# Half maxima joined with one operand in PSUM, own columns in two pairs of banks made ahead, two batches on each engine at every lag

**Profile.** The page is one execution under the profiler, slowest core; times in us unless marked ns, Lnnn a source line. Parts: engine busy times, 40 slices in busy tenths (PEclk is TensorE's granted clock), DMA queues, the critical chain, the costliest instruction groups (busy, mean ns, idle before and its releaser), DMA issues. The chain is left out here.

```text
span 1614.7 us, 20937 instructions
## 1 busy us (share of the span) xinstructions
PE 1150.8 (71%) x7974; PEld 461.8 (29%) x7974; DVE 1269.7 (79%) x1385; ACT 1160.1 (72%) x865; POOL 1224.1 (76%) x606
## 2 busy tenths in 40 slices
PE   6787764876587578738864975697576679666398
PEld 3232100321132123203310321132023457332175
DVE  6577779979887988798788979887994564599744
ACT  2778996998898699869987996998693304433244
POOL 6989997999799889988997999899882101465410
PEclk8899976998799889978996988899797889877699
DMA  2233620351144114312611341143135000000001
GB/s 76 47 68 57 140 58 20 66 112 35 26 87 92 35 35 103 80 26 54 147 41 26 67 110 30 36 90 84 36 74 111 15 8 1 0 1 0 1 0 53
DMA packets 191604, 86.76 MB, mean 54 GB/s; under 512 B 177552, under 2 KB 178576, under 8 KB 188688
## 3 DMA queue, kind: packets, MB, share of 16 engines
q1 hardware_dynamic: 191504, 85.42, 23.8%
HBM read 45.26 MB, written 40.11 MB: 53 GB/s over the span
## 5 line engine op out<-in xcount | busy, mean ns | idle before, releaser
L735 POOL TENSOR_TENSOR diff<-table 128x976 f32<-128x976 f32 (+22 forms) x512 | 1104.0, 2216 | 91.2 <-PE psum L511 78.9
L587 ACT ACTIVATE diff<-diff,posb 128x1952 f32<-128x1952 f32 (+15 forms) x512 | 946.3, 1910 | 139.1 <-DVE diff L693 94.7
L511 PE MATMUL psum<-diff,outw 128*32 128x512 f32 (+15 forms) x4096 | 588.4, 655 | 181.3 <-ACT diff L587 180.6
L693 DVE TENSOR_TENSOR diff<-table,psum 128x976 f32<-128x976 f32 (+22 forms) x512 | 540.0, 1074 | 57.1 <-PE psum L511 29.8
L511 PEld LDWEIGHTS psum<-diff,outw 128*32 128x32 f32 x4096 | 86.0, 114 | 402.3 <-ACT diff L587 370.9
L311 POOL TENSOR_TENSOR diff<-diff,weights 128x4 f32<-128x4 f32 x28 | 33.2, 1190 | 195.6 <-DVE diff L306 195.6
L437 PE MATMUL psum<-weights,band 128*128 128x128 f32 x512 | 134.8, 357 | 26.0 <-DVE side L641 24.7
L437 PEld LDWEIGHTS psum<-weights,band 128*128 128x128 f32 x512 | 95.9, 238 | 199.1 <-issue 138.7
L508 PE MATMUL psum<-mask_rows,mask_sel 4*128 4x64 bf16 x128 | 26.1, 204 | 147.3 <-ACT diff L587 147.1
L620 DVE TENSOR_TENSOR psum<-stat 128x64 f32<-128x64 f32 x7 | 98.5, 14068 | 0.2
L602 DVE COPY stage<-psum 128x512 f32<-128x512 f32 x128 | 87.6, 684 | 14.0 <-PE psum L511 13.9
(11 more groups left out here) (120 smaller groups left out, 1175.1 us busy)
## 6 DMA issues: line engine op xcount, KB each, us to landing
logit_scratch<-stage SPq DMA_DIRECT2D x512, 64.0 KB, 2.0
band<-logit_scratch SPq DMA_DIRECT2D x64, 256.0 KB, 5.1
table<-logit_scratch SPq DMA_DIRECT2D x32, 192.0 KB, 3.9
value_scratch<-side SPq DMA_DIRECT2D x64, 64.0 KB, 2.0
residual<-logit_scratch SPq DMA_DIRECT2D x16, 256.0 KB, 4.7
value<-value_scratch SPq DMA_DIRECT2D x8, 512.0 KB, 3.8
xn<-logit_scratch SPq DMA_DIRECT2D x16, 256.0 KB, 4.8
residual<-xT SPq DMA_DIRECT2D x2, 1024.0 KB, 7.7
```

Source lines behind the costliest of these rows:

```text
L511: mm = pe.matmul(logit_ps[32 * b:32 * b + 32, q % 2, t0:], outw[:, d, :], diff[:, (SLOTS * u + s) % RING, b, t0:], start=False, stop=(d == ...
L587: act.activation(v, v, ACT.Gelu, bias=posb[:, s:s + 1]).then_inc(gelu_done, 1)
L693: dve.tensor_tensor(diff[:, n % RING, 0:nb, t0:], table[:, u % 2, 0:nb, PAD + t0 - s:TP - s], own_ps[:, 0:nb, t0:], ALU.subtract).then_inc ...
L735: pool.tensor_tensor(diff[:, n % RING, nb:, t0:], table[:, u % 2, nb:, PAD + t0 - s:TP - s], table[:, u % 2, nb:, PAD + t0:], ALU.subtract ...
```

**Timings so far.**

| | before |
|---|---|
| median of 3 executions | 1612.8 us (1611.46 to 1615.14) |
| the profiled execution: time / span | 1616.47 us / 1614.7 us |
| busy in the span: TensorE, VectorE, ScalarE, GpSimd | 1150.8, 1269.7, 1160.1, 1224.1 us |
| subtraction on GpSimd (L735), x512 | 1104.0 us, mean 2216 ns |
| Gelu on ScalarE (L587), x512 | 946.3 us, mean 1910 ns; idle before 139.1 us |
| subtraction on VectorE (L693), x512 | 540.0 us, mean 1074 ns |
| join of the half maxima on VectorE (L620), x7 | 98.5 us, mean 14068 ns |

**Reference program.**

```python
disp = (x @ W_disp.T).reshape(Bx, Tx, NH, BD).transpose(0, 2, 1, 3)
disp_win = jnp.pad(disp, pad)[:, :, idx, :]                # 64 lags back
strain = disp_win - disp[:, :, :, None, :]
fused = strain @ strain_fused_w.T + strain_fused_b
bond_feats, damage_feats = (fused[..., :BD], fused[..., BD:])
bond_logits = (gelu(bond_feats + pos_feat) @ bond_out_w.T)[..., 0]
damage = jax.nn.sigmoid((gelu(damage_feats) @ damage_out_w.T)[..., 0] + damage_out_b)
logits = bond_logits - damage * 10.0
weights = jax.nn.softmax(jnp.where(cmask, logits, -jnp.inf), axis=-1)   # over the 64 lags
out = jnp.einsum('bhtw,bhtwd->bhtd', weights, val_win)
```

**Modification.** Four things change. VectorE and GpSimd take two batches each at every lag of every unit. The low half maxima are written to PSUM (to SBUF for the last unit), so the join reads one operand from SBUF and one from PSUM. A unit's own columns lie in a pair of PSUM banks that alternates with the unit's number; TensorE makes them at slots 56 and 58 of the unit before, where it had made them at slot 60 after VectorE's last read of the unit before. The fills of the table and the results of the damage tanh use the same pairs, in place of a bank of their own. Some tanh, join and maximum slots move by one to three.

```diff
-TANH, COMBINE = (8, 9, 12, 13, 16, 18, 21, 22), (13, 14, 16, 18, 22, 23, 25, 27)
-MAXIMUM, SHIFT, EXPONENT, TOTAL = (19, 21, 29, 31), (33, 34, 35, 37), 38, (43, 45, 47, 49)
+TANH, COMBINE = (8, 9, 13, 14, 17, 18, 21, 22), (16, 17, 19, 20, 23, 24, 26, 28)
+MAXIMUM, SHIFT, EXPONENT, TOTAL = (21, 22, 29, 31), (33, 34, 35, 37), 38, (43, 45, 47, 49)
...
-FILL, FILL_OUT, OWN = (40, 44, 48, 52), (45, 49, 53, 57), 60
-VECTOR_BATCHES = [1 if s in (13, 14, 15, 17, 18, 19, 43, 44, 49, 53, 59) else 2 for s in range(SLOTS)]
-FIRST_BATCHES, OWN_BATCHES = 2, 2
+FILL, FILL_OUT, OWN = (40, 44, 48, 52), (45, 49, 53, 57), (56, 58)
+VECTOR_BATCHES = 2
...
-        own_ps = psum[:, 0:OWN_BATCHES, :]
-        spare_ps = psum[:, 3, :]
+
+        own_ps = [psum[:, 2 * k:2 * k + VECTOR_BATCHES, :] for k in range(2)]
...
-    def damage_tanh(k):
-        return psum[:, BU // 2 + k % 2, :]
+    def damage_tanh(v, k):
+        return own_ps[v % 2][:, k % 2, :]
...
+    def low_maxima(v):
+        return stat[:, 3, :] if v == LAST_UNIT else turn_ps[:, 1, W:2 * W]
...
-                columns(spare_ps, u, b).then_inc(filled, 1)
-
-            def own(u):
-                pe.wait_ge(diff_by_vector, SLOTS * u)
-                for b in range(OWN_BATCHES):
-                    columns(own_ps[:, b, :], u, b).then_inc(own_ready, 1)
+                columns(own_ps[u % 2][:, 1, :], u, b).then_inc(filled, 1)
+
+            def own(u, b):
+                pe.wait_ge(late.scaled, B - BU)
+                if u >= 2:
+                    pe.wait_ge(combined, PIECES * (u - 1))
+                if b:
+                    pe.wait_ge(table_ready, BU * (u + 1))
+                columns(own_ps[u % 2][:, b, :], u, b).then_inc(own_ready, 1)
...
-                if k == 1 and 0 < v < LAST_UNIT:
-
-                    act.wait_ge(table_ready, BU * (v + 2))
-                act.activation(damage_tanh(k), damage(v, k), ACT.Tanh, bias=half_db[:, :],
+                if k < 2:
+
+                    act.wait_ge(diff_by_vector, SLOTS * (v + 1))
+                act.activation(damage_tanh(v, k), damage(v, k), ACT.Tanh, bias=half_db[:, :],
...
-                dve.tensor_reduce(stat[:, 2 + n // 2, i], t[:, :, i].rearrange("p w i -> p i w"), AX_X,
-                                  ALU.max).then_inc(maxed, 1)
+                dve.tensor_reduce((stat[:, 2, :] if n < 2 else low_maxima(v))[:, i],
+                                  t[:, :, i].rearrange("p w i -> p i w"), AX_X, ALU.max).then_inc(maxed, 1)
                 if n == 3:
                     dve.wait_ge(maxed, 4 * (v + 1))
-                    dve.tensor_tensor(maxima(v), stat[:, 2, :], stat[:, 3, :], ALU.max).then_inc(max_ready, 1)
+                    dve.tensor_tensor(maxima(v), stat[:, 2, :], low_maxima(v), ALU.max).then_inc(max_ready, 1)
...
-                    n, t0, nb = SLOTS * u + s, s // LQ * LQ, VECTOR_BATCHES[s] if u else FIRST_BATCHES
+                    n, t0, nb = SLOTS * u + s, s // LQ * LQ, VECTOR_BATCHES
                     if s == 0:
                         dve.wait_ge(table_ready, BU * (u + 1))
                         if u:
-                            dve.wait_ge(own_ready, OWN_BATCHES * u)
+                            dve.wait_ge(own_ready, VECTOR_BATCHES * u)
                     if n >= RING:
                         dve.wait_ge(reduced, n - RING + 1)
                     dve.tensor_tensor(diff[:, n % RING, 0:nb, t0:], table[:, u % 2, 0:nb, PAD + t0 - s:TP - s],
-                                      own_ps[:, 0:nb, t0:], ALU.subtract).then_inc(diff_by_vector, 1)
+                                      own_ps[u % 2][:, :, t0:], ALU.subtract).then_inc(diff_by_vector, 1)
...
```

More of the change, by code:

```diff
@@ L339, in attention @@
         m[k] for k in ("stage", "attn", "comb", "cproj_u", "posb", "outw", "shares"))
-    own_ps, spare_ps, logit_ps, turn_ps, side, bandT, wpart, stat, psum = (
-        m[k] for k in ("own_ps", "spare_ps", "logit_ps", "turn_ps", "side", "bandT", "wpart", "stat", "psum"))
+    own_ps, logit_ps, turn_ps, side, bandT, wpart, stat, psum = (
+        m[k] for k in ("own_ps", "logit_ps", "turn_ps", "side", "bandT", "wpart", "stat", "psum"))
     s_x_late, s_load_late, gate_pass = m["s_x_late"], m["s_load_late"], m["gate_pass"]
@@ L516, in produce @@
                         fill(u + 1, FILL.index(s))
-                    if s == OWN and u < LAST_UNIT:
-                        own(u + 1)
+                    if s in OWN and u < LAST_UNIT:
+                        own(u + 1, OWN.index(s))
                     if u == 0:
@@ L608, in combine @@
                 t = flat(wpart[:, rows(k), :])
-                dve.scalar_tensor_tensor(t, damage_tanh(k), -5.0, t, ALU.mult, ALU.add).then_inc(combined, 1)
+                dve.scalar_tensor_tensor(t, damage_tanh(v, k), -5.0, t, ALU.mult, ALU.add).then_inc(combined, 1)
             def maximum(v, n):
@@ L663, in fill_out @@
                     dve.wait_ge(tanh_done, PIECES * (u - 1))
-                dve.tensor_copy(table[:, u % 2, b, PAD:], spare_ps).then_inc(table_ready, 1)
+                dve.tensor_copy(table[:, u % 2, b, PAD:], own_ps[u % 2][:, 1, :]).then_inc(table_ready, 1)
             def put_values(g):
@@ L799, in softmax @@
                     if v >= HG:
-                        sp.wait_ge(own_ready, OWN_BATCHES * (HG - 1))
+                        sp.wait_ge(own_ready, VECTOR_BATCHES * (HG - 1))
                     read_damage(v, 0)
```

**Effect.** Change in run time: -3.1%.

The changed kernel takes 1562.27 us (median of 4 executions, 1558.7 to 1564.31), the kernel before beside it 1612.13 us: a ratio of 0.9689, 95% interval 0.9662 to 0.9716. It is faster by 50 us, not by the 112 us forecast. The profiled execution took 1558.7 us, its span is 1556.9 us. Lines of the changed kernel have other numbers than those of before: the subtractions are L740 (GpSimd) and L698 (VectorE), the Gelu L592, the join L625.

The account below looks back on a forecast made before the run. The prediction took ScalarE and GpSimd, both near 128.5 us a unit, as the bound and put a unit at 133 us: 16 us less in seven units, 112 us, so 1612.8 - 112 = 1501 us, range 1480 to 1540.

Parts of the forecast that it names:

- the 112 us forecast: Whole kernel: 16 us less in each of the seven units that carry a softmax, from 1612.8 to 1501 us.
- The join holds VectorE: Join of half maxima, 64 elements: holds VectorE 13.65 us, ScalarE idles 11.18; expected well under a microsecond after the change.
- The rival story: Join still waits for GpSimd, VectorE holds up the ring, its added work costs 42 us: 1655 us; chance of slower 0.03.
- The even split: Subtractions at eleven lags a unit: GpSimd from 138.7 to 128 us, VectorE 6 us more, to 121 with the shorter join.
- Columns made ahead: VectorE's waits before its subtractions, chiefly at the change of unit: most of 7.3 us goes.
- ScalarE keeps 128.5 us of work: ScalarE's busy time in a unit stays at 128.5 us, so ScalarE and GpSimd both stand near 128.5.
- ScalarE and GpSimd interlock nearly: Over the ring of six they don't interlock perfectly, and VectorE meets other waits in order: a unit put at 133 us.
- a unit takes 133 us: Each unit with a softmax: 133 us in place of 149, 16 us less.
- the 4.5 us above the busiest engine: Allowance in a unit for imperfect interlocking and VectorE's in-order waits, between 128.5 us of busy time and 133 us.

**Why the prediction was right in direction and wrong in size.**

The main cause of the smaller gain (50 us in place of 112): the change moved VectorE's combines to two or three slots behind the tanh that waits for them, and ScalarE lost 12.2 us at those waits in each of six units and 1.9 in the first, 75 us in all. With only the combine slots moved ahead again, the changed kernel took 1491 us in place of 1562. The main cause of the gain that is there: the join of the half maxima, 13.7 us in each of six units and 16.2 in one with both operands in SBUF, 0.229 us with one in PSUM; that alone, put into the kernel before, brought it from 1616 to 1541 us.

Point by point:

- The join holds VectorE, and with one operand in PSUM takes well under a microsecond. Right: 0.229 us. The rival story, in which the join goes on waiting and the kernel loses, did not happen.
- The even split takes some 10.5 us a unit from GpSimd and adds 6 to VectorE. Right. GpSimd's busy time in a unit went from 138.7 to 129.2 us (128 forecast); the mean of VectorE's subtraction went from 1.064 to 1.151 us, 5.6 us for the 64 of a unit, and with the shorter join VectorE stood at 121.0 us in a unit (121 forecast). With that split undone, GpSimd was busy for 139.0 of 139 us and the kernel took 1540 us; with it (and the slots of before) 1494.
- Columns made ahead take most of the 7.3 us for which VectorE waits before its subtractions. Not so: the 4.5 us at the change of unit went, but its waits for the ring grew from 2.9 to 5.1 us. With the shorter join and the uneven split the kernel took 1541 us without these columns and 1540 with them: where GpSimd held the unit, less waiting of VectorE was no gain.
- ScalarE keeps 128.5 us of work, ScalarE and GpSimd interlock nearly, and a unit takes 133 us. This is the step that failed. It goes from busy times with a small allowance for waits, and prices the moved slots at nothing. Measured: 143.35 us a unit, though ScalarE's work was 127.8 us. The size itself was sound for the parts that were priced: with the old slots a unit took 132 us and the kernel 1494 us, where 133 and 1501 had been forecast. Only the 4.5 us above the busiest engine were a guess that no row gave; that about 3 us were measured (132 us against GpSimd's 129.0) is luck.

The missing term could have been read from the diff and the profile before. The tanh of piece k (of the 8 pieces of a unit) needs the combine of piece k - 2, which frees its bank. The old lists have the tanh at 12, 13, 16, 18, 21, 22 and those combines at 13, 14, 16, 18, 22, 23: at most one slot later. The new lists have 13, 14, 17, 18, 21, 22 against 16, 17, 19, 20, 23, 24: two or three later. Two or three slots behind is harmless only while VectorE runs at least as far ahead. The ring of six buffers allows that, but at slots 15 to 28 VectorE also waits, in order, for weighted values and projections that TensorE makes about four slots behind it; in a unit of the kernel before, those waits stood with 4.1 us each. The loop Gelu, weighted values, VectorE's scaling, combine, tanh, Gelu then closes on ScalarE, whose 12.2 us of waiting in a unit nothing gives back. The first unit, where no weighted values are due yet, has the same slots and lost 1.9 us: it is the distance together with these waits that costs.

The parts don't add: with the late combines in place, going back to the join with both operands in SBUF cost about 18 us, not 75 (1580 in place of 1562): the join itself, in six units of seven, took only about 0.9 us there, while ScalarE went on waiting at the tanh.

What stays open: why the join with both operands in SBUF got in after 0.9 us in those six units and only after 11 to 16 us in the others; and what the columns made ahead are worth beside the even split, since no run left them out there. The reason for the new slots isn't known from the runs; with the old slots in the changed kernel VectorE waited less, not more (1.5 us a unit for the weighted values in place of 8.0).

**What to carry to other kernels.**

When program order on several engines is woven by slots, price a moved slot like an added instruction: for each cross-engine pair, compare the distance in slots with the lead that the waiting engine's partner really has at that point, which other in-order waits may make smaller than the ring. Take a small instruction that lasts far longer than its size as a wait, and see which engine's pause ends it: here 75 us lay in seven operations of 64 elements. After removing the largest stall, look for the next limit by the engine whose busy time fills the unit (GpSimd with 139 of 139 us), and undo the parts of a change one by one, since one part can hide the loss of another.

**What the runs showed of the hardware.**

In the kernel before, the join with two SBUF operands did not wait for one GpSimd instruction but for a run of them. GpSimd there (timeline from 384 us; start, length, engine, line, tiles, count):

```profile
382.74 26.26 POOL L735 TENSOR_TENSOR diff<-table 128x976 f32<-128x976 f32 x13
```

Those 13 subtractions follow each other without a pause, 2.02 us each, and the run ends at 409.00 us; the join began at 395.44 and ended at 409.09. So it stood through six ends of a GpSimd instruction before the last and got in when GpSimd paused on a full ring, a pause that VectorE's own stop had brought about. After the last unit, at 1259.8 us, when GpSimd's subtractions were over, the kernel before has the join once more, with operands and result in SBUF: it took 0.226 us. So it is GpSimd's activity, and not the place of the operands by itself, that made it long. The Trainium skill, page "SBUF — State Buffer", section "Who interferes with whom", says that a VectorE instruction with two SBUF inputs contends with a GpSimd instruction that reads SBUF, and that one with at most one SBUF input, outside the 2-port modes, does not. The traces agree with both (13.65 us against 0.229). The same page of the Trainium skill, section "SBUF: two separate sides", has the one that starts first hold the shared ports for "the whole instruction" and the other blocked. Here the wait was longer than one GpSimd instruction; but in six of seven units of the changed kernel with both operands of the join back in SBUF it was as short as that would have it (about 0.9 us, to 0.1 us behind the end of the one instruction that was running). In that same kernel another VectorE instruction with both inputs in SBUF, a multiplication of 512 elements in a layer norm, took 8.34 us once and 0.69 to 1.40 us three times. What decides between the two no run shows.
